# A two-layer graph network whose layers aggregate the neighbours before they multiply by the weights, with a fixed number of edge chunks per node tile summed in PSUM

**Profiler page.** How to read it: one execution, slowest core, us unless ns; L and a number is a source line. 1 busy time by engine, 2 the same in 40 slices (tenths; PEclk the granted TensorE clock), 3 DMA queues, 4 the chain that set the end, 5 groups by cost and what they waited for, 6 DMA issues and landing times.

```text
span 2815.4 us, 38948 instructions
## 1 busy us (share of the span) xinstructions
PE 2414.4 (86%) x7439; PEld 1046.7 (37%) x7439; DVE 2260.0 (80%) x4586; ACT 555.9 (20%) x1926; POOL 1901.0 (68%) x1997
## 2 busy tenths in 40 slices
PE   5899999778899989889989987888888888888887
PEld 2477778523333333333333332222222222222222
DVE  7789999667878888788888876777887777778776
ACT  2366666501111111111111120000000000000000
POOL 1025555667777777777777756777777777777775
PEclk9899999889999999999999999999999999999999
DMA  4222222167777787777778766777777777777776
GB/s 127 89 73 69 70 74 65 43 194 242 243 241 241 242 246 241 240 251 243 242 242 243 244 205 197 230 230 230 232 232 231 230 230 229 229 230 229 229 231 190
DMA packets 212320, 564.47 MB, mean 200 GB/s; under 512 B 41855, under 2 KB 55764, under 8 KB 212274
## 3 DMA queue, kind: packets, MB, share of 16 engines
q0 software_dynamic: 146272, 457.16, 54.4%
q1 hardware_dynamic: 40810, 70.49, 7.8%
q10 hardware_dynamic: 25192, 36.27, 3.6%
HBM read 499.04 MB, written 54.07 MB: 196 GB/s over the span
## 4 chain that ended last, share of the span: by engine, by line
PE 35%; issue 24%; DVE 18%; POOL 11%; DMA 8%; DVEq 2%; ACT 1%; POOLq 0%; ACTq 0%; SPq 0%
PE bank L806 28%; POOL row_ring L584 11%; DMA row_ring<-support,staged_index 7%; PE bank L644 4%; DVE work L1097 3%; DVE acc L1105 2%; DVE work L1053 2%; DVE acc L906 2%; DVE work L1047 2%; DVE row_ring L1018 1%; DVE stats L876 1%; DVEq L1109 1%; PE bank L762 1%; POOL sorted_units L570 1%; DVE place L1022 1%
## 5 line engine op out<-in xcount | busy, mean ns | idle before, releaser
L584 POOL DMA_INDIRECT row_ring<-support,staged_index x1740 | 1664.9, 957 | 565.4 <-issue 499.3
L806 PE MATMUL bank<-row_ring,work 128*128 128x512 f32 x3480 | 1754.8, 618 | 311.3 <-DVE work L1097 160.4
L1105 DVE TENSOR_TENSOR acc<-bank,acc 128x512 f32 x1740 | 1203.0, 691 | 447.2 <-PE bank L806 393.0
L806 PEld LDWEIGHTS bank<-row_ring,work 128*128 128x128 f32 x3480 | 577.7, 190 | 1427.1 <-DVE work L1097 777.2
L1097 DVE TENSOR_SCALAR work<-iota,local_row,weight 128x128 f32<-128x128 f32 x1752 | 648.6, 371 | 1.2 <-issue 1.1
L1369 ACT COPY staged_index<-row_index 128x3 int32 (+1 forms) x584 | 111.9, 193 | 1733.0 <-PE bank L806 1727.4
L570 POOL DMA_INDIRECT sorted_units<-unit_out,dest_now x221 | 227.5, 1030 | 305.0 <-ACT dest_now L1313 242.4
L644 PE MATMUL bank<-wt,hidt 128*128 128x512 f32 (+1 forms) x784 | 383.7, 603 | 1.1 <-ACT hidt L1210 0.9
L1323 ACT ACTIVATE work<-work,row_ring 125x52 f32<-125x52 f32 x850 | 203.8, 324 | 91.9 <-DVE work L1047 91.8
L644 PEld LDWEIGHTS bank<-wt,hidt 128*128 128x128 f32 (+1 forms) x784 | 148.1, 194 | 170.9 <-issue 169.1
L762 PE MATMUL bank<-work 125*128 125x104 f32 x1700 | 205.8, 276 | 4.2 <-ACT work L1323 2.8
(11 more groups left out here) (118 smaller groups left out, 590.5 us busy)
## 6 DMA issues: line engine op xcount, KB each, us to landing
row_ring<-support,staged_index POOLq DMA_INDIRECT x1740, 3.7
xin<-in_x SPq DMA_DIRECT2D x96, 256.0 KB, 3.4
support<-sup ACTq DMA_DIRECT2D x96, 256.0 KB, 3.5
x<-xin SPq DMA_DIRECT2D x48, 256.0 KB, 3.7
xin<-x SPq DMA_DIRECT2D x48, 256.0 KB, 4.2
out<-xin SPq DMA_DIRECT2D x48, 256.0 KB, 3.9
acc<-zeros ACTq DMA_DIRECT2D x17, 612.5 KB
sorted_units<-unit_out,dest_now POOLq DMA_INDIRECT x221
```

What stands on the lines that cost most here:

```text
L584: g.indirect_dma_start(rows[j][:], None, support[ly.n], bass.IndirectOffsetOnAxis(ap=staged_index[:, j:j + 1], axis=0))\
L806: mm(bank[4 + j % 4][:], sel[:, j, :], rows[j][:], start=True, stop=True).then_inc(ly.summed, 1)
L1105: v.tensor_tensor(at, bank[4 + j % 4][:], at, ALU.add).then_inc(ly.added, 1)
```

**Starting point.**

- time, median of 3 runs: 2813.38 us (2811.25 to 2818.18)
- time of the profiled execution: 2817.27 us
- its span: 2815.4 us
- mean granted TensorE clock: 0.983
- PE, DVE, POOL, ACT busy, share of the span: 86%, 80%, 68%, 20%
- 300 to 450 us (sort): PE, DVE busy of 150 us: 146.68, 143.66 us
- 1000 to 1500 us (layer 0): PE, DVE, POOL busy of 500 us: 451.46, 407.15, 378.84 us
- 2000 to 2400 us (layer 1): PE, DVE, POOL busy of 400 us: 332.62, 319.25, 303.74 us
- first gather of layer 0, first gather of layer 1: at 576.36 us, at 1697.71 us

**Reference program.**

```
def _layernorm(x, axis=-1, eps=1e-05): ...

# 6250 nodes, 512 features, 106250 edges (src, dst, edge_weight); dst is sorted, src is not
h = jnp.maximum(_layernorm(x, axis=-1), 0.0)
x = x + L0(h)
h = jnp.maximum(_layernorm(x, axis=-1), 0.0)
x = x + L1(h)

# L0: row = src, col = dst
msgs = x[col] * vals[:, None]
agg = jax.ops.segment_sum(msgs, row, num_segments=n)
return jnp.einsum('nd,od->no', agg, weight)

# L1: row = src, col = dst
support = features @ weight
msgs = support[col] * edge_vals[:, None]
output = jax.ops.segment_sum(msgs, row, num_segments=features.shape[0])
return jax.nn.relu(output)
```

**Change tried.** Both layers now store the normalised rows to DRAM and gather those, sum them, and only then multiply by the weights, once per tile. The dense product of layer 0 is gone from the sort stage. A chunk's sum is taken transposed: four products of 128 columns, with a 128x128 piece of the gathered rows as the stationary operand and the selection matrix as the moving one. Every tile has 17 chunks whose sums stay in one PSUM bank; what exceeds 17 goes into 40 chunks at the start of each layer, which are added in SBUF as before. A layer takes 873 chunks, and the ring has 17 buffers. Per tile VectorE adds the bank and the accumulator once, TensorE multiplies the result by the weights (between chunks 3, 7, 11 and 15 of the next tile), and VectorE adds the residual. In the sort stage a further matmul adds 8192 to the edge's own tile, so that one maximum replaces the multiplication and the sum that picked the rank. The destinations of the units come from 17 masks of VectorE and 221 small matmuls, where before VectorE made and summed 13 masks. A second form of the program, taken where more than 40 chunks are in excess, runs the gathers and the products one after the other.

```diff
--- before.py
+++ after.py
...
 CHUNK_UNITS_LOG = 7 - UNIT_LOG
 CHUNK_UNITS = 1 << CHUNK_UNITS_LOG
 MAX_UNITS = (EDGES + (UNIT - 1) * BLOCKS * TILES) // UNIT
-U = 12
-H = 3
-PARTS = U // H
-CHUNKS = -(-((MAX_UNITS + TILES * (CHUNK_UNITS - 1)) // CHUNK_UNITS) // U) * U
-PASSES = CHUNKS // U
-SPAN = 18
-USE_AT = 11
+U = 17
+STAGES = ((0, 4), (4, 4), (8, 4), (12, 5))
+PARTS = len(STAGES)
+SLOTS = U
+CAP = SLOTS * CHUNK_UNITS
+OVER = 40
+CHUNKS = OVER + TILES * SLOTS
+LATE_ROUNDS = -(-((MAX_UNITS + TILES * (CHUNK_UNITS - 1)) // CHUNK_UNITS) // U)
 PART_AT = (3, 7, 11, 15)
-TAIL_PART_AT = (1, 2, 3, 4)
-BODY = 2 * SPAN
-BODIES = CHUNKS // BODY - 1
-TAIL = 2 * H
-SPREAD_CHUNKS = BODIES * BODY + TAIL
-TCHUNKS = -(-CHUNKS // P) * P
-SPILL = CHUNKS * CHUNK_UNITS
+AGG_AT = 1
+USE_AT = 9
+BODIES = TILES // 2
+TCHUNKS = -(-max(CHUNKS, LATE_ROUNDS * U) // P) * P
+SPILL = TCHUNKS * CHUNK_UNITS
...
-            def turn_tile(d, t, j, n):
-                pe.wait_ge(d.hid_ready, t + 1)
-                if not isinstance(t, int) or t >= 2:
-                    pe.wait_ge(d.hidt_ready, t - 1)
-                for q in range(KB):
-                    last = nc.tensor.transpose(bank[j % 2][:, q * P:q * P + n], hid[j % 2][0:n, q * P:(q + 1) * P],
-                                               ident[0:n, 0:n])
-                last.then_inc(d.turned, 1)
...
-            def slot(t, j2):
-
-                if not isinstance(t, int) or t < TILES:
-                    turn_tile(dense[0], t, j2, rows_of(t))
-                if not isinstance(t, int) or t >= 1:
-                    product(dense[0], t - 1, 1 - j2, rows_of(t - 1))
...
+            pe.wait_ge(step_parts_ready, 1)
+            for b in range(BLOCKS):
+                pe.wait_ge(unit_masked, b + 1)
+                for u in range(UCOLS):
+                    at = (b * UCOLS + u) * 2
+                    last = mm(dest_sum[:, at:at + 2], unit_mask[b % MASKS][:, u * P:(u + 1) * P], step_parts[:, b, :],
+                              start=True, stop=True)
+                last.then_inc(dest_counted, 1)
...
             def rank(b, h, gr):
                 no = (GROUPS * h + gr) % 2
                 group = b * GROUPS + gr
                 if not isinstance(b, int) or group >= 2:
-                    pe.wait_ge(ranked_done, group - 1)
+                    pe.wait_ge(placed, group - 1)
                 at = bank[4 + no]
                 mm(at[0:EP, 0:GC * TILES], before[:], onehot[:, bass.ds(group * GC * TILES, GC * TILES)],
                    start=True, stop=False)
+
+                mm(at[0:EP, 0:GC * TILES], own[:], onehot[:, bass.ds(group * GC * TILES, GC * TILES)],
+                   start=False, stop=False)
                 for i in range(GC):
                     k = gr * GC + i
...
-            def chunk(ly, c, j, uses):
+            def wait_chunk(ly, c, j, uses):
 
                 pe.wait_ge(ly.sel_ready, c + 1)
                 pe.wait_ge(ly.gathered[j], uses * 16 + 16)
+
+            def sum_chunk(ly, at, j, first, last):
+
+                for q in range(KB):
+                    done = mm(at[:, q * P:(q + 1) * P], rows[j][:, q * P:(q + 1) * P], sel[:, j, :],
+                              start=(first and (last or q == 0)), stop=(last and (first or q == KB - 1)))
+                done.then_inc(ly.summed, 1)
+
+            def over_chunk(ly, c, j, b4, uses):
+
+                wait_chunk(ly, c, j, uses)
                 if not isinstance(c, int) or c >= 4:
                     pe.wait_ge(ly.added, c - 3)
-                mm(bank[4 + j % 4][:], sel[:, j, :], rows[j][:], start=True, stop=True).then_inc(ly.summed, 1)
-
-            def spread():
-                def layer_spread(ly, d):
-                    def body(it):
+                sum_chunk(ly, bank[4 + b4], j, True, True)
+
+            def product_part(ly, t, k, q):
+
+                n = rows_of(t)
+                if q == 0:
+                    pe.wait_ge(ly.aggt_ready, t + 1)
+                    if not isinstance(t, int) or t >= 2:
+                        pe.wait_ge(ly.x1_ready, t - 1)
+                part = mm(bank[2 + k][0:n, :], aggt[k][:, q * P:q * P + n], wt[ly.n][:, q, :],
+                          start=(q == 0), stop=(q == KB - 1))
+                if q == KB - 1:
+                    part.then_inc(ly.product, 1)
+
+            def usual():
+                for ly in layer:
+                    for c in range(OVER):
+                        over_chunk(ly, c, c % U, c % 4, c // U)
+
+                    def span(t, k, it):
+                        for i in range(SLOTS):
+                            j, more = (OVER + i) % U, (OVER + i) // U
+                            wait_chunk(ly, t * SLOTS + (OVER + i), j, t + more)
+                            if i == 0 and (not isinstance(t, int) or t >= 2):
+                                pe.wait_ge(ly.aggt_ready, t - 1)
+                            sum_chunk(ly, bank[k], j, i == 0, i == SLOTS - 1)
+                            if i in PART_AT and (not isinstance(t, int) or t >= 1):
+                                product_part(ly, t - 1, 1 - k, PART_AT.index(i))
+                    span(0, 0, 0)
+                    span(1, 1, 0)
+                    with pe.Fori(1, BODIES) as it:
                         for k in range(2):
-                            t = it * 2 + (k - 2)
-                            dense_too = d is not None and (not isinstance(it, int) or t >= 0)
-                            if dense_too:
-                                turn_tile(d, t, k, P)
-                            for i in range(SPAN):
-                                at = k * SPAN + i
-                                chunk(ly, it * BODY + at, at % U, it * (BODY // U) + at // U)
-                                if dense_too and i in PART_AT:
-                                    product_part(d, t, k, P, PART_AT.index(i))
-                    spans(pe, body)
-                    if d is not None:
-                        turn_tile(d, TILES - 3, 0, P)
-                    for j in range(TAIL):
-                        chunk(ly, BODIES * BODY + j, j, BODIES * (BODY // U))
-                        if d is not None and j in TAIL_PART_AT:
-                            product_part(d, TILES - 3, 0, P, TAIL_PART_AT.index(j))
-                    if d is not None:
-                        turn_tile(d, TILES - 2, 1, P)
+                            span(it * 2 + k, k, it)
+                    span(TILES - 1, 0, BODIES)
+                    for q in range(KB):
+                        product_part(ly, TILES - 1, 0, q)
+
...
+            def mask(b):
+
+                if b >= MASKS:
+                    dve.wait_ge(dest_counted, b - MASKS + 1)
+                v.tensor_scalar(unit_mask[b % MASKS], unit_iota, bounds[:, b:b + 1], None, ALU.is_ge)\
+                    .then_inc(unit_masked, 1)
+            mask(0)
+            dve.wait_ge(step_sums, 1)
+            counted_step(v.tensor_tensor(steps_i[:], step_sum, spill[:], ALU.add))
+            v.tensor_scalar(split_step[:, :, 0], steps_i[:], 8, None, ALU.arith_shift_right).then_inc(unit_steps, 1)
             next(steps)
...
+            counted_step(v.tensor_scalar(split_step[:, :, 1], steps_i[:], 255, None, ALU.bitwise_and))
+            v.tensor_copy(step_parts[:], split_step[:]).then_inc(step_parts_ready, 1)
+            for b in range(1, BLOCKS):
+                mask(b)
+                t = COUNTING + 2 + b // 2
+                if b % 2 == 0 and t < EARLY:
+                    slot(t, t % 4, t // 4)
...
-            for first in range(0, UCOLS, MASKS):
-                some = range(first, min(first + MASKS, UCOLS))
-                if first:
-                    dve.wait_ge(unit_dest_done, first)
-                for u in some:
-                    v.scalar_tensor_tensor(out=unit_mask[u - first], in0=unit_start[:, :, 1:TW],
-                                           scalar=unit_id[:, u:u + 1], in1=shift_step[:],
-                                           op0=ALU.is_le, op1=ALU.mult).then_inc(unit_masked, 1)
-                for u in some:
-                    dve.wait_ge(unit_masked, u + 1)
-                    v.tensor_reduce(unit_dest[:, :, u], unit_mask[u - first], AX.X, ALU.add)\
-                        .then_inc(unit_dest_done, 1)
-                    t = COUNTING + 3 + u // 2
-                    if u % 2 == 0 and t < EARLY:
-                        slot(t, t % 4, t // 4)
...
-                v.tensor_tensor(ranked[no][:], bank[4 + no][0:EP, 0:GC * TILES].rearrange("p (k t) -> p k t", k=GC),
-                                onehot[:, bass.ds(group * GC * TILES, GC * TILES)]
-                                .rearrange("p (k t) -> p k t", k=GC), ALU.mult).then_inc(ranked_done, 1)
-                dve.wait_ge(ranked_done, group + 1)
-                v.tensor_reduce(place[:, gr * GC:(gr + 1) * GC], ranked[no][:], AX.X, ALU.add).then_inc(placed, 1)
+                v.tensor_reduce(place_i[:, gr * GC:(gr + 1) * GC],
```

(183 more changed lines are left out.)

833 lines of the change are left out of this document (329 added, 504 removed).

**After the run.** Faster: a run takes 3.0% less time than it did.

The changed kernel takes 2728.90 us (median, 2728.11 to 2732.38) against 2814.07 us before: a ratio of 0.9696, 95% interval 0.9684 to 0.9709, 85 us faster. The span of its profiled execution is 2726.0 us, its mean granted TensorE clock 0.955.

What follows compares the result with a forecast made beforehand. It took TensorE and VectorE to bound the sort and GpSimd's gathers the layers. 2813 - 80 (sort) + 8 (gathers) - 6 (ring) + 4 (end) = 2739, lowered to 2736 us for slack; range 2695 to 2790.

Steps and rivals of the forecast that it cites:

- The main cause: Sort stage: TensorE and VectorE both nearly full, 146.68 and 143.66 of 150 us, so two limits matter there.
- TensorE stops being the limit: Sort stage: TensorE loses 213 us of dense products and transposes, gains at most 32.5 us of rank matmul.
- Size of the sort's gain: Sort stage: 80 us saved, from roughly 56 us less VectorE work, some 20 us less waiting, a few us on destinations.
- a few us: Sort stage: the saving expected from computing the destinations, partly eaten by a longer chain ahead of them.
- longer chain of small steps: Sort stage, ahead of the destinations: more small steps in a row eat part of the few us saved there.
- VectorE takes over as the limit: Sort stage: once TensorE is relieved VectorE sets the pace, with roughly 56 us less work of its own.
- The layers' pace: Both layers: GpSimd sets the pace at 1.25 us a gather, 0.95 plus 0.30 of issue; fewer VectorE adds earn nothing.
- 6 more gathers: Layers: gathers rise from 870 to 873, 2 x 3 x 1.25 = 8 us more.
- the deeper ring: Layers: more gather buffers give back about 6 us of waits.
- TensorE in the layers: Layers, per tile: 136 x 0.11 + 8 x 0.43 = 18.4 us of TensorE, under 21.3 us of gathers.
- The ends: The kernel's end gets one product longer, about 4 us; the chain between the layers stays as it was.
- slack: Final adjustment: deepened slack lowers the summed forecast from 2739 to 2736 us.

**Why the prediction was right.**

- The main cause. In the 200 us from 200 to 400 us of the old sort, TensorE was busy 195 us and VectorE 191. The change relieves both: it takes the transposes and the product of layer 0, 213 us of TensorE, out of the sort, and 56 us of multiplication off VectorE, for 35.5 us of an extra rank matmul. The old kernel with three quarters of that product left out gained 6 us, with the maximum alone it lost 8 us, and with both it gained 56 us, its 17 blocks falling from 386.8 to 327.5 us. The changed kernel with TensorE's dense work put back took 2810.7 us, with the multiplication put back 2785.2 us, against 2728.9 us. In the sort each relief counts only beside the other.
- "TensorE stops being the limit" had one thing wrong. TensorE was the busiest engine of the old sort, but the chain of work that ended last (followed back from the last instruction, at each step to what released it) ran through VectorE from 200 to 400 us (63%, and 34% of issue) and through no TensorE instruction. That is why 6 us was all that came of taking 136 us off TensorE (the forecast behind that run was 20 to 40 us). TensorE stood close behind: with VectorE relieved and the extra matmul added it was busy 200 of 200 us, and the kernel got slower.
- Size of the sort's gain. Forecast was 80 us, measured 77.5 us (first gather of layer 0 at 498.9 instead of 576.4 us). The total is right, its parts are not, and that they made up for each other was luck. The 17 blocks, from the first to the last permutation, gave 50.8 us, where the forecast put nearly everything. The start, up to the first permutation, gave 30.4 us, where it put "a few us" less something for a longer chain of small steps. From the last permutation to the first gather it took 3.7 us more.
- The start, the missed part. TensorE had 16 tiles of dense work standing in its queue there before. In VectorE's timeline the first rank is taken at 115.6 instead of 138.7 us. With TensorE's dense work back in the changed kernel the start took 157.8 us, against 128.7 without it and 159.1 before. With three quarters of the product out of the old kernel, but its old destination masks kept, it took 155.8 us, and 151.6 us with the maximum besides. So neither the new masks nor most of the dense work's absence is enough by itself. That the two together give the 30.4 us is likely but not shown: in the old kernel the transposes and a quarter of the product were still there. The chain of small steps cost little: the masks begin at 90.05 us, where the old ones began at 97.47 us.
- "VectorE takes over as the limit" holds for the changed kernel, with little to spare. VectorE is busy 188 of 200 us in the new blocks and is 53% of the chain there (issue 33%, TensorE 10%, no scatter). But GpSimd's scatters fill 193 us with their issue, for they grew from 1.03 to 1.20 us on average, and waited 6.9 us. In the old kernel with both edits they left no wait at all and were the whole chain. What putting VectorE's 56 us back costs by itself stays open: that kernel took 56 us more, but TensorE's permutations, slower there at a mean granted clock of 0.76, are 39% of its chain.
- The layers' pace. It was forecast that a gather takes 1.25 us with its issue whatever the other engines do, so that taking VectorE from 407 to 199 of 500 us busy would earn nothing, that 6 more gathers cost 8 us, and that the deeper ring gives 6 us back. The pace was GpSimd's, as forecast, but the gathers got a little shorter: the mean fell from 957 to 947 ns, the longest from 1427 to 1037 ns. From the first to the last gather of a layer this is 1094.3 to 1093.4 us and 1100.0 to 1092.1 us, 8.8 us less in all although 6 gathers more are made. The idle time per gather stayed at 0.31 us, so the ring gave nothing that shows; the 6 us were a term that nothing here bears out. The gather takes 956 to 958 ns in the four kernels with the old layers and 947 ns in the four with the new ones, so the layers' new form shortens it; whether by VectorE's lighter load was not tested.
- TensorE in the layers. 18.4 us of TensorE per tile was forecast, under 21.3 us of gathers, and so the transposed sum with four times as many matmuls costs no time. A 128-column matmul with its own weight load takes 0.11 us, as forecast: 32 of them took 3.73 us. Busy time looks alarming (464 of 500 us), but with three quarters of the products left out it fell to 432 and the time stayed at 2730 us. The page "TensorE: Matmul & The Clock Gate" of the Trainium skill (section "LDWEIGHTS (loading the stationary operand)") has the load of stationary data depend on its columns alone, 107 ns by its formula for 128 of them. The trace agrees so far as those 32 matmuls, each with a 128-column load of its own, followed each other every 0.11 us.
- The ends. Between the layers GpSimd waits 23.0 instead of 27.0 us, where no change was forecast. From the last gather to the end it is 18.7 instead of 17.7 us, where 4 us more were forecast. With the gathers the layers gave some 12 us, where the forecast had 6 us of loss. The sum gave a gain of 74 us, and 3 us more for "slack", for which it names no row; measured were 85 us.

**What to carry to other kernels.**

Where two engines are each over 95% busy in a stage, cost every part of a change for both: here a relief of TensorE alone was worth 6 us, one of VectorE that gave TensorE some work cost 8 us, and an edit that is useless or harmful alone can be half of a large gain. Read the chain beside the busy shares: the busiest engine, TensorE, was not the one that held the old sort up. Then ask which engine is third; here GpSimd set the pace as soon as both others were relieved in the old kernel. And where one engine's issue sets the pace of a stage (1.25 us a gather), work may be moved onto the others up to that pace for nothing, so that the place to unload is the stage where they are the limit.

**What the runs showed of the hardware.**

GpSimd's scatters last longer beside certain runs of VectorE's work. VectorE and GpSimd in the kernel after (start, duration):

```profile
301.11 1.48 DVE L979 TENSOR_TENSOR work<-iota,row_ring 125x1280 f32<-125x1280 f32 x1
...
301.71 1.71 POOL L542 DMA_INDIRECT sorted_units<-row_ring,dest_now  x1 [0.30 <-issue]
302.51 0.69 DVE L982 TENSOR_TENSOR work<-work,row_ring 125x520 f32<-125x520 f32 x1
...
303.70 0.76 DVE L976 TENSOR_TENSOR work<-iota,row_ring 125x520 f32<-125x520 f32 x1
...
303.73 0.95 POOL L542 DMA_INDIRECT sorted_units<-row_ring,dest_now  x1 [0.30 <-issue]
```

L979 and L982 both read two operands from SBUF and follow each other without a gap until 303.20 us. The scatter that began in them ends at 303.42 us, 0.22 us later, and takes 1.71 us; the one at 303.73 us takes 0.95 us. That one began beside L976, which reads two operands from SBUF too and is followed by the next L979 at once, and yet it was not stretched: it ends 0.22 us after L976. The scatter at 304.99 us again ends 0.23 us after the next L982. So not every scatter beside such a pair is stretched; in these rows the ones that began within L979 were. The mean scatter is 1.18 to 1.22 us in the five kernels that rank by the maximum, and 1.03, 1.03 and 1.07 us in the three that multiply. The same two instructions exist in all of them, so what differs is when they meet the scatters; that was not tested further. The page "SBUF — State Buffer" of the Trainium skill (section "Who interferes with whom") has a VectorE instruction with two SBUF inputs contend with a GpSimd instruction that reads SBUF, for ports that one of them locks. The trace agrees so far as the three scatters ended 0.22 to 0.23 us behind such an instruction.

An engine that becomes less busy can become slower. TensorE's mean granted clock from 200 to 400 us was 1.00 before, 0.91 after, and 0.76 in the changed kernel with the multiplication put back, with idle stretches of 1.5 to 3.0 us ahead of the slow groups. In the slow group of the last of these kernels the granted clock was 0.50, the lower level, 1.2 GHz, and twenty permutation matmuls took 4.56 us, against 2.46 us at the full clock. The page "TensorE: Matmul & The Clock Gate" of the Trainium skill (section "What's actually happening") has the two states 1.2 and 2.4 GHz; the trace agrees with these 0.50 and 1.00. What it cost the changed kernel was not measured by itself. The old kernel with both edits kept a clock of 1.00 and sorted its blocks in 327.5 us, the changed one in 336.0 us.
